# A fused transformer stack: new order of steps, full-height decay rows, biases on GpSimd, router logits from normed tokens

## The edit

- The rules that made the list of steps are replaced by a written list. Up to the tail of att1's first half it is nearly the list of before; from ffn1 on the steps stand in another order. The distance products, scores and weighted values of att1's second half become steps of their own (x, s, v), as do the weights of the routers (t, wt).
- The decay rows of att2 are spread over the partitions by a matmul with all 128 rows (those beyond 8 are zero) in place of 8.
- The weighted sum of the expert biases b2 of moe0 to moe3 is formed on GpSimd from a copy of b2 on all partitions; before, TensorE turned the weights (step ct) and multiplied them by b2.
- For moe1 to moe3 the router logits are computed from the normed tokens and corrected on VectorE by mean and deviation. The transposes of the unnormed tokens and their drains fall away.

```diff
+ORDER = """
+att0.0: head body1 body2 tail att0.1: body2 ffn0.0: head body1 att0.1: tail ffn0.1: head ffn0.0: body2 ffn0.1: body1
+ffn0.0: tail att1.0: scores ffn0.1: body2 att1.0: body1 body2 tail
+ffn0.1: tail att1.1: x0 x1 ffn1.0: hx hl att1.1: x2 x3 ffn1.0: t0 att1.1: s0 ffn1.0: t1 u0 t2 att1.1: x4 s1 ffn1.0:
+u1 y0 u2 y1 u3 y2 att1.1: x5 s2 ffn1.0: u4 att1.1: x6 s3 x7 s4 x8 s5 x9 s6 x10 s7 ffn1.0: y3 u5 att1.1: x11 s8 x12
+s9 ffn1.0: y4 u6 y5 att1.1: x13 s10 x14 ffn1.0: y6 last att1.1: s11 x15 s12 s13 s14 s15 scores soft v0 v1 ffn1.0: n0
+n1 att1.1: v2 v3 v4 v5 ffn1.0: n2 att1.1: v6 v7 v8 v9 v10 v11 ffn1.0: n3 att1.1: v12 v13 v14 v15 body2 tail att2.0:
+hx hg flog ffn1.1: hx hl att2.0: g0 g1 g2 g3 ffn1.1: t0 att2.0: g4 g5 em ffn1.1: t1 t2 u0 u1 y0 u2 y1 u3 y2 u4
+att2.0: cols rows0 ffn1.1: y3 u5 y4 u6 att2.0: rows1 sc0g0 ffn1.1: y5 att2.0: sc1g0 rows2 ffn1.1: y6 att2.0: val0g0
+rows3 val1g0 ffn1.1: last n0 n1 n2 att2.0: sc0g1 sc1g1 out0 mv0 val0g1 ffn1.1: n3 att2.0: val1g1 out1 mv1 m0 m1 m2
+att2.1: hx hg flog g0 att2.0: m3 m4 att2.1: g1 g2 g3 g4 g5 em cols rows0 att2.0: m5 n0 n1 n2 n3 att2.1: rows1 sc0g0
+ffn2.0: hx att2.1: sc1g0 rows2 ffn2.0: hl t0 t1 att2.1: val0g0 rows3 val1g0 sc0g1 sc1g1 out0 mv0 ffn2.0: u0 t2 u1 u2
+u3 t3 att2.1: val0g1 val1g1 ffn2.0: y0 u4 att2.1: out1 mv1 m0 m1 m2 ffn2.0: u5 y1 u6 u7 att2.1: m3 m4 m5 ffn2.0: y2
+u8 u9 att2.1: n0 n1 ffn2.0: y3 u10 att2.1: n2 ffn2.0: u11 y4 att2.1: n3 ffn2.0: u12 u13 y5 att3.0: k ffn2.0: u14 u15
+y6 ffn2.1: hx hl t0 ffn2.0: y7 last n0 n1 n2 ffn2.1: t1 u0 t2 ffn2.0: n3 ffn2.1: u1 u2 u3 t3 att3.0: hx ffn2.1: y0
+u4 att3.0: hq v hg gate ffn2.1: u5 y1 u6 u7 y2 att3.0: off0 diag0 diag1 ffn2.1: u8 att3.0: off1 diag2 diag3 ret0
+off2 diag4 diag5 ret1 ffn2.1: u9 att3.0: tok0 off3 diag6 diag7 ret2 ffn2.1: y3 u10 u11 y4 u12 u13 att3.0: off4 diag8
+diag9 ret3 ffn2.1: y5 u14 att3.0: tok1 off5 diag10 diag11 ret4 off6 diag12 diag13 ret5 tok2 ffn2.1: u15 att3.0: off7
+diag14 diag15 ffn2.1: y6 att3.0: ret6 ret7 tok3 rn0 rn1 rn2 rn3 rn4 rn5 rn6 rn7 ffn2.1: y7 last n0 n1 att3.0: px
+ffn2.1: n2 att3.0: pl p0 ffn2.1: n3 att3.0: p1 p2 p3 p4 p5 att3.1: hx k att3.0: p6 p7 p8 att3.1: hq v att3.0: p9
+moe0.0: head lg wt att3.1: hg moe0.0: h00 h01 h02 h03 h10 h11 xe2 h12 att3.1: gate off0 diag0 diag1 off1 diag2
+moe0.0: h13 bias xe3 y0 h20 h21 att3.1: diag3 moe0.0: h22 att3.1: ret0 off2 diag4 diag5 moe0.0: h23 y1 h30 att3.1:
...
+lg moe1.0: h32 moe1.1: wt moe1.0: h33 y2 y3 last moe1.1: h00 h01 moe1.0: tail moe1.1: h02 h03 h10 h11 xe2 h12 h13
+bias xe3 y0 moe2.0: head moe1.1: h20 moe2.0: lg moe1.1: h21 h22 h23 moe2.0: wt moe1.1: y1 h30 h31 h32 h33 y2 y3 last
+moe2.0: h00 h01 moe1.1: tail moe2.0: h02 h03 h10 h11 xe2 h12 h13 bias xe3 y0 moe2.1: head moe2.0: h20 moe2.1: lg
+moe2.0: h21 h22 h23 moe2.1: wt moe2.0: y1 h30 h31 h32 h33 y2 y3 last moe2.1: h00 h01 moe2.0: tail moe2.1: h02 h03
+h10 h11 xe2 h12 h13 bias xe3 y0 moe3.0: head moe2.1: h20 moe3.0: lg moe2.1: h21 h22 h23 moe3.0: wt moe2.1: y1 h30
...
+    for word in ORDER.split():
+        if word[-1] == ":":
+            name, hf = word[:-1].split(".")
+        else:
+            out.append((word, name, int(hf)))
+    return out
 
...
-        if (part, name, hf) == ("u4", "ffn1", 0):
-            turns["att1", 1, "s", "out"] = use("s", "beside")
+        if (part, name, hf) == ("v0", "att1", 1):
+            use("s", "out")
...
-            use("a", "xt"), use("a", "xh"), use("d", "logits")
+            if name == "moe0":
+                use("a", "xt")
+            use("a", "xh")
         if name[:3] == "moe":
-            if part == "ct":
-                use("d", "combT")
-            if part == "bias":
-                use("d", "bias")
+            if part == "lg":
+                use("d", "logits")
             if part[0] == "h" and part != "head":
...
-        negrun = [scratch[0:NB * MH, 2560 + 512 * hf:3072 + 512 * hf].rearrange("p (b s) -> p b s", b=NB) for hf in range(2)]
+        negruns = [scratch[:, 2560 + 512 * hf:3072 + 512 * hf].rearrange("p (b s) -> p b s", b=NB) for hf in range(2)]
+        negrun = [n_[0:NB * MH] for n_ in negruns]
...
+        b2all = W[:, 3072:3072 + L3 * E3 * D].rearrange("p (l e d) -> p l e d", l=L3, e=E3)
+        bias3, btmp = [CX[:, hf, :, :] for hf in range(2)], W[:, 5120:5632].rearrange("p (t d) -> p t d", t=T)
...
+            for hf in range(2):
+                sp.wait_ge(norm_done[hf], NORM["ffn2"] + 1)
+            sp.dma_start(b2all, b2_in).then_inc(b2_loaded, 16)
...
-                if (part, name, hf) in (("scores", "att1", 0), ("u0", "ffn1", 0)):
-
-                    hq = int(name == "ffn1")
-                    pool.wait_ge(ctx_loaded, 32)
-                    pool.wait_ge(norm_done[hq], NORM["att1"])
+                if name == "att1" and (part == "scores" and hf == 0 or part[0] == "x"):
+
+                    if part in ("scores", "x0"):
+                        pool.wait_ge(ctx_loaded, 32)
+                        pool.wait_ge(norm_done[hf], NORM["att1"])
+                    hq = hf
                     for k, dl in enumerate(shared(hq)):
+                        if hf and dl != int(part[1:]):
...
+                if part == "bias":
+                    l = int(name[3])
+                    if (l, hf) == (0, 0):
+                        pool.wait_ge(b2_loaded, 16)
+                    C = combs[hf][:, 0:T * E3].rearrange("p (t e) -> p t e", t=T)
+
+                    def weighted_bias(dst, e):
+                        return pool.tensor_tensor(dst, C[:, :, e].unsqueeze(2).broadcast_to([P, T, D]),
+                                                  b2all[:, l, e, :].unsqueeze(1).broadcast_to([P, T, D]), ALU.mult)
+
+                    pool.wait_ge(comb_ready, seen(comb_ready))
+                    weighted_bias(bias3[hf], 0)
+                    settle(weighted_bias(btmp, 1))
+                    for e in range(2, E3):
+                        settle(pool.tensor_tensor(bias3[hf], bias3[hf], btmp, ALU.add))
+                        settle(weighted_bias(btmp, e))
+                    pool.tensor_tensor(bias3[hf], bias3[hf], btmp, ALU.add).then_inc(bias_ready, 1)
                 if (part, name, hf) == ("hx", "att2", 0):
 
                     pool.wait_ge(score_filled, turns["att1", 1, "s", "out"].filled)
+                    for n_ in negruns:
+                        pool.memset(n_, 0.0)
                     pool.tensor_copy(ident16, ident)
                     pool.tensor_copy(mask16, addmask[:, 0:P]).then_inc(mask16_done, 1)
                 if (part, name, hf) == ("head", "ffn0", 0):
...
                 elif part in ("head", "hx"):
-                    drain(at["a", "xt"], XT[:, hf, :])
+                    if ("a", "xt") in at:
+                        drain(at["a", "xt"], XT[:, hf, :])
...
             def moe_logits(name, hf):
                 l = int(name[3])
-                pe.wait_ge(act_drained, turns[name, hf, "a", "xt"].drained)
-                tokens(turns[name, hf, "d", "logits"], XT[:, hf, :], sm("g3w")[:, l * E3:(l + 1) * E3], E3)
+                turn, which = turns[name, hf, "d", "logits"], "xt" if l == 0 else "xh"
+                pe.wait_ge(act_drained, turns[name, hf, "a", which].drained)
+                if (l, hf) == (0, 0):
+
+                    mm(bank(turn)[:, T * E3:(T + L3) * E3], sm("ones"), sm("g3w"), start=True, stop=True)
+                tokens(turn, (XT if l == 0 else turned)[:, hf, :], sm("g3w")[:, l * E3:(l + 1) * E3], E3)
...
-                        if (name, hf) == ("ffn1", 0) and e - 1 in VALUE_DISTANCES:
-
-                            weighted(1, VALUE_DISTANCES[e - 1])
...
-                    sel = few("sel", MH * P).rearrange("p (h m) -> p h m", h=MH)
+
+                    sel = sm("rows")[:, 0:MH * P].rearrange("p (h m) -> p h m", h=MH)
                     two = [bank(at["a", "rows", h, st]) for st in range(2)]
-                    mm(two[0][:, :], sel[:, h, :], negrun[hf][:, :, :], start=True)
-                    mm(two[1][:, 0:2 * P], sel[:, h, :], negrun[hf][:, :, P:S], start=True)
+                    mm(two[0][:, :], sel[:, h, :], negruns[hf][:, :, :], start=True)
+                    mm(two[1][:, 0:2 * P], sel[:, h, :], negruns[hf][:, :, P:S], start=True)
                     for st in range(2):
...
-                        turn_tiles(at["a", "xt"], XN[:, hf, :, :] if l == 0 else Z[l % 2][hf])
+                        if l == 0:
+                            turn_tiles(at["a", "xt"], XN[:, hf, :, :])
                         turn_tiles(at["a", "xh"], XH[:, hf, :, :])
-                        if l == 0:
-                            moe_logits(name, hf)
...
-                            pe.wait_ge(xe_ready, seen(xe_ready))
+                            pe.wait_ge(xe_ready[hf], seen(xe_ready[hf]))
                         feats(at["a", "h", e, c], wa[:, e, c, :], xe_of[hf][e % 2], act_filled)
-                    if part == "ct":
-                        b_ = bank(at["d", "combT"])
```

(110 more changed lines are left out.)

20 lines of the change are left out of this document (12 added, 8 removed), and 4 rows, old and new, of the table out.

## What the kernel has to compute

```python
x = x + tanh(g_xattn[1]) * L1_xattn(layernorm(x), ctx)   # each token: 16 heads of 8 attend to each other
x = x + tanh(g_ffn[1])   * L1_ffn(layernorm(x))          # 6 experts of 128, top 2 of sigmoids, one shared
x = x + tanh(g_xattn[2]) * L2_xattn(layernorm(x), ctx)   # mLSTM, 4 heads, 256 x 256 decay matrix
x = x + tanh(g_ffn[2])   * L2_ffn(layernorm(x))          # 8 experts of 256, top 2 of a softmax
x = x + tanh(g_xattn[3]) * L3_xattn(layernorm(x), ctx)   # retention, 16 heads
x = x + tanh(g_ffn[3])   * L3_ffn(layernorm(x))

def L3_ffn(x):                                           # four layers of this:
    logits = x @ rw + rb
    vals, idx = top_k(softmax(logits), 2); vals = vals / vals.sum(-1)
    xhat = (x - mean(x)) * rsqrt(var(x) + 1e-5)
    xe = xhat * g[e] + b[e]                              # per expert e of 4
    y = gelu(xe @ w1[e] + b1[e]) @ w2[e] + b2[e]         # 128 -> 512 -> 128
    x = sum over e of comb[e] * (x + y[e])               # comb: vals at the chosen experts
```

## Baseline

| | |
|---|---|
| median of 3 runs | 835.46 us (831.17 to 837.2) |
| the profiled execution: its time, its span | 835.0 us, 833.4 us |
| TensorE busy | 712.0 us (85%) |
| VectorE busy | 443.3 us (53%) |
| ScalarE busy | 287.4 us (34%) |
| GpSimd busy | 66.7 us (8%) |
| mean granted TensorE clock | 0.885 |

### Profiler output for the unedited kernel

One profiled execution on the slowest core, in us unless ns is written; L12 is line 12 of the kernel. 1 busy time (PEld: TensorE's weight loads), 2 busy tenths in 40 slices (PEclk: granted clock), 3 DMA queues, 4 the chain that ended last, 5 costly groups with the idle time before them and its releaser, 6 DMA issues.

```text
span 833.4 us, 12216 instructions
## 1 busy us (share of the span) xinstructions
PE 712.0 (85%) x4784; PEld 490.8 (59%) x4784; DVE 443.3 (53%) x1355; ACT 287.4 (34%) x534; POOL 66.7 (8%) x87
## 2 busy tenths in 40 slices
PE   5679998997776869689989955696899999999997
PEld 2667676665434545345656643364666867777776
DVE  5557686176685442435876456554553353353431
ACT  1348675440222332322222221333143343333422
POOL 4200010040500000100100000000000000000000
PEclk9659999999687965559999996699899999999999
DMA  4710030500000003000101003000001100200000
GB/s 133 167 45 1 2 144 1 202 1 0 0 1 0 1 0 152 0 1 1 39 0 39 1 1 75 1 2 1 1 1 50 53 1 14 88 1 1 2 13 13
DMA packets 11865, 26.03 MB, mean 31 GB/s; under 512 B 801, under 2 KB 10273, under 8 KB 10785
## 3 DMA queue, kind: packets, MB, share of 16 engines
q1 hardware_dynamic: 11664, 25.13, 9.4%
q10 hardware_dynamic: 144, 0.13, 0.1%
HBM read 18.33 MB, written 0.52 MB: 23 GB/s over the span
## 4 chain that ended last, share of the span: by engine, by line
PE 56%; DVE 11%; ACT 2%; POOL 2%; issue 2%; DVEq 0%; ACTq 0%
PE bank L894 56%; DVE arena L1836 2%; POOL RS L651 1%; DVE XN L1649 1%; POOL W_scratch L697 1%; DVE hidden L1813 1%; DVE X L1449 1%; DVE st L1640 1%; ACT hidden L742 0%; DVE W_scratch L1964 0%; ACT W_scratch L855 0%; ACT W_scratch L742 0%; DVE arena L1466 0%; DVE V L1649 0%; DVE mv L1643 0%
## 5 line engine op out<-in xcount | busy, mean ns | idle before, releaser
L732 ACT ACTIVATE hidden<-bank,small 128x512 f32<-128x512 f32 x154 | 105.5, 687 | 159.1 <-PE bank L894 159.0
L894 PE MATMUL bank<-arena 128*128 128x512 f32 (+1 forms) x288 | 132.2, 592 | 0.0
L894 PEld LDWEIGHTS bank<-arena,hidden 128*128 128x128 f32 x1024 | 118.2, 192 | 12.9 <-issue 10.5
L894 PE MATMUL bank<-arena,hidden 128*128 128x128 f32 x1024 | 118.5, 275 | 1.2 <-DVE W_scratch L1964 1.2
L894 PE MATMUL bank<-XT,W_scratch 128*128 128x512 f32 x200 | 106.6, 670 | 0.0
L1964 DVE SCALAR_TENSOR_TENSOR W_scratch<-bank,comb,W_scratch 128x128 f32<-128x128 f32 x128 | 36.0, 344 | 107.4 <-PE bank L894 107.4
L894 PEld LDWEIGHTS bank<-W_scratch,hidden 128*128 128x128 f32 x560 | 69.4, 196 | 25.5 <-issue 16.9
L651 POOL TENSOR_TENSOR RS<-VE,mhalf 128x4 f32<-128x4 f32 (+1 forms) x24 | 28.3, 1180 | 687.2 <-DVE VE L1645 337.6
L894 PE MATMUL bank<-W_scratch,hidden 128*128 128x128 f32 x560 | 70.8, 281 | 9.9 <-DVE arena L1836 5.7
L894 PEld LDWEIGHTS bank<-arena 128*128 128x128 f32 (+1 forms) x288 | 49.2, 191 | 46.6 <-issue 45.5
L894 PEld LDWEIGHTS bank<-XT,W_scratch 128*128 128x128 f32 x200 | 39.8, 216 | 40.6 <-issue 35.2
(11 more groups left out here) (231 smaller groups left out, 965.2 us busy)
## 6 DMA issues: line engine op xcount, KB each, us to landing
arena<-w_dram SPq DMA_DIRECT2D x4, 2048.0 KB, 7.9
W_scratch<-w_dram SPq DMA_DIRECT2D x1, 3072.0 KB, 11.1
q<-hidden SPq DMA_DIRECT2D x12, 128.0 KB
W_scratch<-w_dram SPq DMA_DIRECT2D x1, 1536.0 KB, 6.3
k<-W_scratch SPq DMA_DIRECT2D x12, 128.0 KB
q<-W_scratch SPq DMA_DIRECT2D x12, 128.0 KB
W_scratch<-w_dram SPq DMA_DIRECT2D x1, 1344.0 KB, 9.2
small<-small_dram SPq DMA_DIRECT2D x1, 1319.5 KB, 14.6
```

The costliest lines, as they stand in the source:

```text
L732: act.activation(dst, src, func, **kw).then_inc(act_drained, 1)
L894: return pe.matmul(dst, lhsT, rhs, start=start, stop=stop, is_transpose=turn or None, skip_group_check=True)
```

## Timing with the edit

Run time went down by 7.5%.

The kernel after takes 773.82 us, the median of four runs: 769.91, 770.36, 777.27 and 1655.52 us. The 835.46 us of the kernel before is also a median of four runs. The ratio of the two is 0.9254, with a 95% interval of 0.9179 to 0.9329. The profiled execution has a span of 768.1 us, against 833.4 us before: 65.3 us less. The mean granted clock rose from 0.885 to 0.918.

A forecast was written before the change was run, and what follows sets the result against it. TensorE was taken to set the time from 600 us on, with half-clock decay rows and idle gaps costing time in the middle. 835.5 - 21 - 8 - 18 = 788 us, 80% between 765 and 811 us.

The forecast's parts named there:

- matmuls taken off TensorE in the last block: From 600 us to the end: bias product, turning of weights and second transposes leave TensorE, about 21 us less.
- the decay rows: In the middle: with 128 partitions and feed-forward matmuls between the rows, the clock stays up for a good part, 8 us less.
- idle time closed by the new order: Between 180 and 600 us: the new order wins part of TensorE's idle gaps, 18 us less.
- GpSimd's bias at no charge: Last block: seven GpSimd operations a segment, 0.74 us apiece, 5 us, charged nothing because TensorE has expert matmuls meanwhile.
- the strongest rival: Eight segments: in-order engines wait, GpSimd's bias late for first expert's drain, 3 us each, about 840 us; slower chance 0.04.
- the first place: Slice 210:240, TensorE idle 8.5 us: second feed-forward put beside the distance scores, only part won as VectorE is busy.
- the second place: Slice 510:540, TensorE idle 14.5 us: first layer of the last block put beside the end of the retention.

## Review

### Why the prediction was right, and where its sum was off

The time came out at 773.8 us (770.4 without the run of 1655.5 us), inside the range of 765 to 811 and 14 us below the predicted 788. Direction and range held. The sum was 21 us for matmuls taken off TensorE in the last block, 8 for the decay rows, and 18 for idle time closed by the new order, 47 in all. The runs put the three at about 17, 13 and 35 us, 65 in all. (The 13 and the 35 are worked out below; the 17 is 822.6 us with the 128-row matmuls alone, less 811.2 with everything but the order, plus 6 us that the way of writing the old order cost that run.) The errors of the first two, 4 too much and 5 too little, nearly cancel, which is luck; the third term was half of what was measured, and the time stayed inside only because the range was wide.

The main cause of the gain lies in the middle. From the end of att1 to the end of ffn2's first half the kernel took 169.4 us before and 130.4 after, 39.0 of the 65.3 us between the two profiled spans. The matmuls there are the same, but TensorE's busy time fell from 141.4 to 112.3 us, because its granted clock rose from 0.76 to 0.95 (of the levels 1.2 and 2.4 GHz), and its idle time fell by 10.0 us. Two parts of the change do this together. With the 128-row decay matmuls put alone into the kernel before, the stretch lost 13.4 us of busy time and no idle time (clock 0.84), and the kernel took 822.6 us instead of 835.3. The other 26 us of the stretch came with the order. This was tried too: with all other parts of the change but the steps in the order of before (and the bias step in its new place) the kernel took 811.2 us, 40.8 us more than after, of which about 6 come from how the old order had to be written for that run and 27.1 lie in this stretch.

**The last block: right in its reason, a little high in size.** I counted 21 us for matmuls taken off TensorE, and the block got 22.5 us shorter, but not by them alone. In the order of before, without those matmuls, it took 225.8 us instead of 242.1, so 16.3 us are theirs; the other 6.2 came with the order, which now runs a part of layer 1 earlier, beside the retention. The agreement of 21 with 22.5 is in part luck. With the bias products put back on TensorE the kernel took 786.3 us, 15.9 more than after, near the 17.6 that their busy rows add up to. The dropped transposes were not tried by themselves.

**GpSimd's bias at no charge: wrong as put.** I put GpSimd's seven operations a segment at 0.74 us each, 5 us, and argued that TensorE has expert matmuls to do meanwhile. They take 1.05 to 1.33 us each, about 8 us a segment, and TensorE has work meanwhile only because the new list adds the bias behind the making of the third expert's input, both on VectorE. With the bias step ahead of that one in six of the eight segments the kernel after took 796.9 us, 24 to 27 more; in the order of before the same place made it 850.8 us instead of 811.2, slower than the kernel before. The loss that I named as the strongest rival (in-order engines waiting for each other, 3 us a segment) is real: 3.2 us for a wait, and 0.6 to nearly 1 times as much again in slower matmuls behind it. It comes through the input of the third expert, and not through the drain of the first that I had named. The change escapes it by where the step stands.

**The decay rows: right mechanism, size low.** 8 us were counted; the rows alone gave 12.7 us in the old order, and putting 8 rows back into the new order cost 12.3 us (782.6 us). The extra came from neighbours: a stretch at half the clock slows every matmul in it, and I had priced the row matmuls alone.

**The order: the step that failed.** I had 18 us for it, all from idle time between 180 and 600 us, in two places: where the second feed-forward lies beside the distance scores, and where the first layer of the last block lies beside the end of the retention. As a count of idle time the 18 us are good: from 180 us to the end of the second retention half TensorE is idle for 85.4 us before and 67.1 after. But the first place gave nothing: att1's second half ended at 257.8 us before and 258.0 after. VectorE was already busy for 22.9 us of the 30 from 210 to 240 us, and now is for 26.6 us. The stretch that holds the second place, from the end of ffn2's first half to the end of the second retention half, lost 10.6 us of idle time, and the middle, which I had not named, 10.0. What the step left out is the clock, which I had priced for the decay rows only. The order's gain is about 35 us: between the kernel before with 128 rows and the kernel after, the middle stretch lost, besides 10.0 us of idle time, 15.6 us of busy time, at a clock that went from 0.84 to 0.95. I read this as waits taken away by the feed-forward matmuls now mixed into the gates and decay rows, and with each wait the slow matmuls behind it. The trace of the order of before with 128 rows agrees: its four low stretches there stand behind slices of 6 us in which TensorE was busy for only 1.1 to 2.9 us. But no run took the waits away alone, and which of the regrouped steps brought how much was not tried. The Trainium skill, in "TensorE: Matmul & The Clock Gate", section "Part 1: The HAM clock gate (the "warmup" mystery)", says that the clock gate knows two rates, 1.2 and 2.4 GHz, chosen by how busy the array has lately been; by that rule a wait also slows what follows it, and this case's traces agree: six 128x512 products took 5.47 us behind a wait and 2.82 us without. They also show a case where being at work was not enough to bring the clock back: behind the same wait of 6.81 us TensorE was busy with 8-row matmuls for 32.7 of 37 us at a clock of 0.54, and with 128-row ones for 32.1 us at 0.91.

### What to carry to other kernels

Price a wait of TensorE by the clock behind it as well as by its length: read busy time and granted clock of a stretch with equal matmuls before and after, since here 29 of 39 us won were busy time and only 10 idle. Where matmuls with few rows stand together, zero rows are worth a try: at equal clock 8 and 128 rows took the same time here, and behind a wait the clock came back sooner with 128, for 12 to 13 us in all. When work moves to a slower engine, look in the in-order list of the engine that picks up the result: one step too early there cost 24 to 40 us here.

### What the runs showed of the hardware

VectorE and GpSimd got in each other's way. Timeline of VectorE in one segment of the kernel after, then GpSimd's in the same place:

```profile
...
649.15 4.55 DVE L1334 TENSOR_SCALAR V<-W_scratch,mv,RS 128x128 f32<-128x128 f32 x4 [1.14 <-POOL RS L608]
...
653.89 1.13 DVE L1960 TENSOR_TENSOR base<-base,small 128x16 f32<-128x16 f32 x1
655.06 1.34 DVE L1904 TENSOR_SCALAR arena<-turned,small 128x512 f32<-128x512 f32 x1
657.56 1.14 DVE L1932 SCALAR_TENSOR_TENSOR W_scratch<-W_scratch,csum,CX 128x128 f32<-128x128 f32 x4 [1.16 <-POOL CX L681]
...
```

```profile
...
649.09 1.05 POOL L672 TENSOR_TENSOR CX<-comb,W_scratch 128x512 f32<-128x512 f32 x1
650.09 1.05 POOL L672 TENSOR_TENSOR W_scratch<-comb,W_scratch 128x512 f32<-128x512 f32 x1
...
656.20 1.33 POOL L681 TENSOR_TENSOR CX<-CX,W_scratch 128x512 f32<-128x512 f32 x1
```

The four instructions that norm the tokens (L1334) took 4.55 us together while GpSimd formed the bias; all twenty such instructions from 600 us on, after, and then with the biases on TensorE (minimum, median and maximum in ns):

```profile
...
L1334 DVE TENSOR_SCALAR V<-W_scratch,mv,RS x20: 340/1085/1428, 602.8 to 712.4; 128x128 f32<-128x128 f32 x20
...
```

```profile
...
L1329 DVE TENSOR_SCALAR V<-W_scratch,mv,RS x20: 340/343/347, 607.6 to 722.1; 128x128 f32<-128x128 f32 x20
...
```

The median is 1085 ns beside GpSimd and 343 ns without it, about one GpSimd instruction (1.05 to 1.3 us) for each. A small product is hit too: L1960, 128x16, took 1.13 us, and 0.18 us in the run with the biases on TensorE. The Trainium skill, in "SBUF — State Buffer", section "Who interferes with whom", has it that VectorE's 2-port modes and GpSimd share one pair of ports under an exclusive lock, so that the later one blocks for the whole instruction; the trace agrees in size, with 1085 ns against 343, though no run shows which mode VectorE was in. Nothing waited long for it here, as TensorE had work: from 545 us on it waited 1.3 us in all for expert inputs.
